# Making the quarter sums of W0 in the buffer of a unit that is already split, with GpSimd's queue for their writes and for the B rows

## What was changed

In pair 0 the sums were made ahead of the split of the unit that uses them (products Q5, P6, Q4, P7; the operand loaded again beside its addend). Now they are made one product earlier, in place, in the buffer of a unit that has just been split: A21 is added to A11 after P1's unit, A22 to that sum after Q5's, A12 to that after P6's, and A21 to A22 after Q3's. The result is written to `w0_made`, by GpSimd's queue instead of ScalarE's, and pair 0 loads it from there as the other pairs do. The B rows are loaded by GpSimd's queue instead of SyncE's. In the seam SyncE's order is new, two of the steps at which parts are formed come one step earlier, and in the second layer VectorE's `sum_t` comes after `lo_y`.

```diff
-    def summed(j, p):
-        return j == 0 and p in (Q5, P6, Q4, P7)
+    def grows(j, p):
+        return j == 0 and p in (P1, Q5, P6, Q3)
+    MADE_BY = {Q5: P1, P6: Q5, Q4: P6, P7: Q3}
...
         if j == NP - 1:
-            return unit(j, ENDS[quarter], 3) + (5, 5, 4, 6)[quarter]
+            return unit(j, ENDS[quarter], 3) + (5, 5, 3, 5)[quarter]
...
     ring = [("w", 0)]
     for n in range(NU):
+        if n > 0 and grows(*at[n][:2]):
+            ring.append(("+", n))
         if n + 1 < NU:
             ring.append(("w", n + 1))
-            if summed(*at[n + 1][:2]):
-                ring.append(("+", n + 1))
+        if n == 0:
+            ring.append(("+", 0))
         ring.extend(("x", pp, g) for pp, g in fills_at.get(n, ()) if pp % 7 in FORMED)
...
# SyncE, wait_free(e), ahead of a load into a ring buffer
                 if kind == "w":
                     sp.wait_ge(w_lo_done, n + 1)
-                    if summed(*at[n][:2]):
+                    if grows(*at[n][:2]):
                         wait_saved(sp, n)
# SyncE, load_w(n)
-                if p in (P6, Q4):
-                    wait_saved(sp, unit(0, Q5 if p == P6 else P6, q))
-                load_raw(place_of["w", n], (a11, a12, a11, w0_made[0, v], a22, w0_made[1, v], a21)[p])
-                if summed(j, p):
-                    load_raw(place_of["+", n], (None, None, a21, a22, None, a12, a22)[p])
+                if j == 0 and p in MADE_BY:
+                    wait_saved(sp, unit(0, MADE_BY[p], q))
+                load_raw(place_of["w", n], (quarter(0, 0, c, g), quarter(0, 1, c, g), w0_made[0, v], w0_made[1, v],
+                                            quarter(1, 1, c, g), w0_made[3, v], w0_made[2, v])[p])
+            def load_added(n):
+                p, q = at[n][1:]
+                c, g = ORDER[q]
+                load_raw(place_of["+", n], quarter(*{P1: (1, 0), Q5: (1, 1), P6: (0, 1), Q3: (1, 0)}[p], c, g))
# SyncE, step n
+                    if n > 1 and grows(*at[n - 1][:2]):
+                        load_added(n - 1)
                     load_w(n)
+                    if n == 1:
+                        load_added(0)
...
-                for t in range(8 * NP):
-                    if n == (step_after(b_last(t - 1) - 1) if t > 0 else 0):
-                        load_b(t)
# SyncE, the seam
-            keep_y(NP - 1, Y22, 0)
-            keep_y(NP - 1, Y12, 0)
             load_r(0, E_P1, 2, weight)
             load_t(0, 2, weight)
             load_t(0, 3, weight)
+            keep_y(NP - 1, Y22, 0)
+            keep_y(NP - 1, Y12, 0)
+            load_r(0, E_Q3, 1, weight)
+            load_r(0, E_Q3, 2, weight)
+            load_y(0, E_Q5)
+            load_r(0, E_P1, 3, weight)
             keep_y(NP - 1, Y22, 1)
-            load_r(0, E_P1, 3, weight)
-            load_y(0, E_Q5)
             keep_y(NP - 1, Y12, 1)
+            load_r(0, E_Q3, 3, weight)
             store_parts(NP - 1, Y22)
             load_r(0, E_Q3, 0, weight)
-            load_r(0, E_Q3, 1, weight)
-            load_r(0, E_Q3, 2, weight)
+            load_y(0, E_Q3)
             store_parts(NP - 1, Y12)
# GpSimd, step n
+            def save_w(n):
+                p, q = at[n][1:]
+                c, g = ORDER[q]
+                pool.wait_ge(w_summed, n_summed[n])
...             # for Q5's diagonal units the identity is added here
+                pool.dma_start(w0_made[{P1: 0, Q5: 1, Q3: 2, P6: 3}[p], 2 * c + g], raw_of("w", n)[:, :]
+                               ).then_inc(w_saved[place_of["w", n] % 4], 16)
...
-                elif plus_i(*at[n]):
+                elif plus_i(*at[n][1:]):
                     add_i_to_w(n)
+                if n > 0 and grows(*at[n - 1][:2]):
+                    save_w(n - 1)
                 for t in range(8 * NP):
-                    if t % 8 in (4, 5) and n == b_last(t - 1):
-                        add_b(t)
+                    if n == (b_last(t - 1) if t > 0 else 0):
+                        load_b(t)
# ScalarE, hi_w(n)
-                elif sums:
-                    act.wait_ge(w_summed, n_summed[n])
-                if sums:
-                    act.dma_start(w0_made[(None, None, 0, 1, None, 3, 2)[p], 2 * c + g], raw_of("w", n)[:, :]
-                                  ).then_inc(w_saved[place_of["w", n] % 4], 16)
# VectorE
             def sum_w(n):
-                wait_loaded(dve, "w", n)
                 wait_loaded(dve, "+", n)
+                dve.wait_ge(w_lo_done, n + 1)
...             # step n
                 if n > 0:
                     lo_w(n)
-                if n + 1 < NU and summed(*at[n + 1][:2]):
-                    sum_w(n + 1)
+                if n > 0 and grows(*at[n][:2]):
+                    sum_w(n)
...             # in step 0 behind the split of x
+                if n == 0:
+                    sum_w(0)
# VectorE, second layer, step v
                 if v < NV:
                     lo_k(b, p, i)
-                    if p in (E_P1, E_Q3, E_P2):
-                        sum_t(b, p, i)
...
+                if v < NV and p in (E_P1, E_Q3, E_P2):
+                    sum_t(b, p, i)
                 part(NU + v)
```

More of the change, by code:

```diff
@@ L118, in cond_resid_kernel, with plus_i, sum_plus_i @@
     b_at = {b_last(t): t for t in range(8 * NP)}
-    def summed(j, p):
-        return j == 0 and p in (Q5, P6, Q4, P7)
-    def plus_i(j, p, q):
-        return ORDER[q] in ((0, 0), (1, 1)) and (p in (P1, Q3) or (j == 0 and p in (Q5, P6, P7)))
+    def grows(j, p):
+        return j == 0 and p in (P1, Q5, P6, Q3)
+    def plus_i(p, q):
+        return p in (P1, Q3) and ORDER[q] in ((0, 0), (1, 1))
+    def sum_plus_i(j, p, q):
+        return j == 0 and p == Q5 and ORDER[q] in ((0, 0), (1, 1))
+    MADE_BY = {Q5: P1, P6: Q5, Q4: P6, P7: Q3}
     def xa_count(pp):
@@ L142, in cond_resid_kernel @@
     for n in range(NU):
+        if n > 0 and grows(*at[n][:2]):
+            ring.append(("+", n))
         if n + 1 < NU:
             ring.append(("w", n + 1))
-            if summed(*at[n + 1][:2]):
-                ring.append(("+", n + 1))
+        if n == 0:
+            ring.append(("+", 0))
         ring.extend(("x", pp, g) for pp, g in fills_at.get(n, ()) if pp % 7 in FORMED)
     place_of = {key: e for e, key in enumerate(ring)}
-    n_summed = list(itertools.accumulate(int(summed(*at[n][:2])) for n in range(NU)))
-    n_plus_i = list(itertools.accumulate(int(plus_i(*at[n])) for n in range(NU)))
+    n_summed = list(itertools.accumulate(int(grows(*at[n][:2])) for n in range(NU)))
+    n_plus_i = list(itertools.accumulate(int(plus_i(*at[n][1:])) for n in range(NU)))
+    n_sum_plus_i = list(itertools.accumulate(int(sum_plus_i(*at[n])) for n in range(NU)))
     def saves_before(n):
         return sum(1 for e in range(place_of["w", n] % 4, place_of["w", n] + 1, 4)
-                   if ring[e][0] == "w" and summed(*at[ring[e][1]][:2]))
+                   if ring[e][0] == "w" and grows(*at[ring[e][1]][:2]))
     def freed_at(e):
         kind, n = ring[e][:2]
-        return n if kind == "w" else n - 1 if kind == "+" else fill_step(n, ring[e][2])
+        return fill_step(n, ring[e][2]) if kind == "x" else n
     def step_after(d):
@@ L235, in cond_resid_kernel @@
         w_plus_i = sem("w_plus_i")
+        w_sum_plus_i = sem("w_sum_plus_i")
         w_saved = [sem(f"w_saved{i}") for i in range(4)]
@@ L419, in load_a @@
                              lora_a_cols[bass.ds(lora, 1)].rearrange("l p e -> (l p) e")).then_inc(a_loaded, 16)
[L421 to L429, removed]
             def place(j, quarter):
@@ L576, in _ @@
                     store_o(b - 1, E_Q4, 0)
-                load_r(b, E_Q3, 3, weight)
+                if b > 0:
+                    load_r(b, E_Q3, 3, weight)
                 load_r(b, E_P2, 0, weight)
-                load_y(b, E_Q3)
                 if b > 0:
+                    load_y(b, E_Q3)
                     store_o(b - 1, E_Q4, 1)
@@ L625, in add_i_to_w @@
             def add_i_to_w(n):
[L627 to L630, removed]
+                wait_loaded(pool, "w", n)
                 tile = diagonal(raw_of("w", n))
@@ L633, in add_i_to_w, with load_b @@
                                         ).then_inc(w_plus_i, 1)
-            def add_b(t):
+            def save_w(n):
+                p, q = at[n][1:]
+                c, g = ORDER[q]
+                pool.wait_ge(w_summed, n_summed[n])
+                if sum_plus_i(*at[n]):
+                    tile = diagonal(raw_of("w", n))
+                    nc.gpsimd.tensor_tensor(tile, tile, eye[:, :].unsqueeze(1).broadcast_to([P, UK, P]), ALU.add
+                                            ).then_inc(w_sum_plus_i, 1)
+                    pool.wait_ge(w_sum_plus_i, n_sum_plus_i[n])
+                pool.dma_start(w0_made[{P1: 0, Q5: 1, Q3: 2, P6: 3}[p], 2 * c + g], raw_of("w", n)[:, :]
+                               ).then_inc(w_saved[place_of["w", n] % 4], 16)
+            def load_b(t):
```

(24 more changed lines are left out.)

## What the kernel has to compute

```python
def layer0(x, ids, W0, bias, A, B):              # x (8, 512, 2048), W0 (2048, 2048)
    r = einsum('bsd,od->bso', x, W0) + bias
    h = einsum('bsd,brd->bsr', x, A[ids])        # rank 16
    return r + einsum('bsr,bor->bso', h, B[ids])
x = x + layer0(x, ids_lora, W0, bias, A, B)
x = x + einsum('bsi,boi->bso', x, W1[ids_weight])  # W1 (8, 2048, 2048)
```

## Where the time went without the edit

| what | value |
|---|---|
| time, median of 3 runs | 2601.25 us (2600.53 to 2601.36) |
| the profiled execution | 2602.39 us, span 2600.7 us |
| TensorE busy | 2540.9 us (98%), 11136 matmuls, mean granted clock 0.991 |
| VectorE busy | 1659.5 us (64%) |
| ScalarE busy | 971.6 us (37%) |
| GpSimd busy | 141.0 us (5%) |
| DMA | 600.58 MB, mean 231 GB/s |
| low part of a W0 unit, VectorE | 2291 ns |
| high part of a W0 unit, ScalarE | 1912 ns |
| load of 1 MB of W0, issue to landing, median | 7.0 us |
| load of 1 MB of a made sum, median | 5.0 us |

### Profiler output for the unedited kernel

The page is one execution under the profiler, slowest core; times in us unless marked ns, Lnnn a source line. Parts: engine busy times, 40 slices in busy tenths (PEclk is TensorE's granted clock), DMA queues, the critical chain, the costliest instruction groups (busy, mean ns, idle before and its releaser), DMA issues.

```text
span 2600.7 us, 26693 instructions
## 1 busy us (share of the span) xinstructions
PE 2540.9 (98%) x11136; PEld 2098.7 (81%) x11136; DVE 1659.5 (64%) x970; ACT 971.6 (37%) x631; POOL 141.0 (5%) x117
## 2 busy tenths in 40 slices
PE   8989799999999999999997999999999999999999
PEld 6878588888888888888886888888888888888887
DVE  4556664555545655455566777767767776776774
ACT  4222233222232322323224454454535445454542
POOL 0000010000000000000000100101010010101000
PEclk9999899999999999999998999999999999999999
DMA  6686785566555665556567886959678695967854
GB/s 250 230 301 243 283 318 199 194 224 208 187 202 181 225 208 186 215 172 222 184 211 258 253 283 186 350 157 303 230 229 289 181 355 160 294 239 222 296 176 132
DMA packets 134269, 600.58 MB, mean 231 GB/s; under 512 B 13445, under 2 KB 30981, under 8 KB 82181
## 3 DMA queue, kind: packets, MB, share of 16 engines
q1 hardware_dynamic: 108016, 538.03, 56.6%
q0 software_dynamic: 23680, 44.05, 9.6%
q10 hardware_dynamic: 2452, 16.79, 1.6%
HBM read 489.76 MB, written 109.05 MB: 230 GB/s over the span
## 4 chain that ended last, share of the span: by engine, by line
PE 89%; DMA 5%; DVE 3%; ACT 1%; issue 1%; SPq 1%; ACTq 0%; DVEq 0%; POOLq 0%
PE ps L1299 15%; PE ps L1301 15%; PE ps L1302 15%; PE ps L1206 14%; PE ps L1207 14%; PE ps L1208 14%; DMA raw<-in_x_units 1%; PE ps L1216 1%; DMA w_made<-raw 1%; PE ps L1160 1%; PE ps L1159 1%; DMA b_in<-in_lora_b_rows 1%; DMA y_in<-y_parts 1%; DMA y_parts<-u 1%; DVE xa L919 0%
## 5 line engine op out<-in xcount | busy, mean ns | idle before, releaser
L1299 PE MATMUL ps<-w_hi,yc_hi 128*128 128x512 f32 x1792 | 698.9, 390 | 15.1 <-ACT c L873 12.0
L1206 PE MATMUL ps<-x_hi,w_hi 128*128 128x512 f32 x1776 | 693.6, 391 | 11.8 <-DVE x_lo L924 7.9
L1301 PE MATMUL ps<-w_lo,yc_hi 128*128 128x512 f32 x1792 | 698.6, 390 | 0.0
L1302 PE MATMUL ps<-w_hi,yc_lo 128*128 128x512 f32 x1792 | 698.4, 390 | 0.0
L1207 PE MATMUL ps<-x_lo,w_hi 128*128 128x512 f32 x1776 | 693.2, 390 | 0.0
L1208 PE MATMUL ps<-x_hi,w_lo 128*128 128x512 f32 x1776 | 692.9, 390 | 0.0
L900 DVE TENSOR_TENSOR w_lo<-raw,w_hi 128x2048 fp32r<-128x2048 f32 x111 | 254.1, 2291 | 295.7 <-ACT w_hi L709 295.5
L709 ACT CAST w_hi<-raw 128x2048 fp32r<-128x2048 f32 x111 | 212.1, 1912 | 521.9 <-PE ps L1208 282.9
L1299 PEld LDWEIGHTS ps<-w_hi,yc_hi 128*128 128x128 f32 x1792 | 337.5, 188 | 85.8 <-issue 15.8
L1206 PEld LDWEIGHTS ps<-x_hi,w_hi 128*128 128x128 f32 x1776 | 334.8, 189 | 82.4 <-issue 11.9
L1302 PEld LDWEIGHTS ps<-w_hi,yc_lo 128*128 128x128 f32 x1792 | 337.3, 188 | 70.2
(11 more groups left out here) (76 smaller groups left out, 1451.4 us busy)
## 6 DMA issues: line engine op xcount, KB each, us to landing
k_raw<-in_weight_units SPq DMA_DIRECT2D x76, 1024.0 KB, 6.9
raw<-in_base_units SPq DMA_DIRECT2D x71, 1024.0 KB, 7.0
raw<-w_made SPq DMA_DIRECT2D x56, 1024.0 KB, 5.0
y_in<-y_parts SPq DMA_DIRECT2D x112, 512.0 KB, 6.9
raw<-in_weight_units SPq DMA_DIRECT2D x52, 1024.0 KB, 7.0
xa<-in_x_units SPq DMA_DIRECT2D x39, 1024.0 KB, 6.4
raw<-in_x_units SPq DMA_DIRECT2D x32, 1024.0 KB, 6.7
T<-in_weight_units SPq DMA_DIRECT2D x32, 1024.0 KB, 11.3
```

Source lines behind the costliest of these rows:

```text
L1206: nc.tensor.matmul(bank, wh[:, r, o], xh[:, r, :], start=first, stop=False, skip_group_check=True)
L1299: nc.tensor.matmul(bank, yh[:, k, s], kh[:, r, :], start=(starts and r == 0), stop=False, skip_group_check=True)
L1301: nc.tensor.matmul(bank, yh[:, k, s], kl[:, r, :], start=False, stop=False, skip_group_check=True)
L1302: mm = nc.tensor.matmul(bank, yl[:, k, s], kh[:, r, :], start=False, stop=(stops and r == UK - 1), skip_group_check=True)
```

## Measured

About level: a run takes 0.15% more time than it did.

The changed kernel takes 2605.09 us (median of 20 runs, 2600.55 to 2608.0); the kernel before took 2601.1 us in 20 runs beside it (2597.79 to 2603.86). The ratio is 1.0015, with a 95% interval of 1.0008 to 1.0021: 4 us slower, where a gain of 15 us, to 2586 us, was forecast.

A forecast was written before the change was run, and what follows sets the result against it. TensorE's matmul stream was taken to bound the kernel. The terms: 2601 - 23 (near 278 us) - 4 (130 to 195 us) - 10 (seam) + 22 (P1) = 2586 us, range 2556 to 2610.

The forecast's parts named there:

- TensorE bounds the kernel: Whole kernel: time is TensorE's matmul stream at 4.43 per us plus what it loses in a few places, as missing matmuls.
- The seam: Seam: parts formed a step earlier and loads filling gaps gain about 10 us; Y12's store still waits behind other transfers.
- The loss in P1: First 90 us: P1 now sums and writes; three links of write, load and split lose 12 to 30 us, taken as 22.
- a loss of 8.8 us between 130 and 195 us: Pair 0, 130 to 195 us: 39 matmuls short, 8.8 us, of which perhaps 4 us go.
- the loss of 23 us near 278 us: Pair 0, 260 to 325 us: 103 matmuls short, 23 us, taken to go whole, as Q4 and P7 no longer sum.
- B rows no longer stand behind waits for a write: Pair 0, SyncE's queue: B rows freed of waits for a write; named among the things removed, without its own size.
- The way to the other side: Crowded start: GpSimd's writes take 12 us each, P1 loses 45 us, seam gives nothing: 2619 us; slower by over 0.2%: 0.21.

## Looking back

### Why the prediction was wrong

The change is three changes, and their effects nearly cancel (matmuls that are missing against TensorE's full rate of 4.43 per us are called lost time below): the seam's new order gives 15.3 us (alone it took 2585.85 us against 2601.12), the B rows on GpSimd's queue give 10.9 us more (both together 2574.93 us), and the new way of making the sums of W0 takes 30.2 us (2605.1 us). The main cause of the measured outcome is that last part. In the changed kernel the largest price in it is the ring buffer that is held through the write: with the buffer free at the sum, at the same bytes and on the same queue, the kernel took 2581.25 us, 23.8 us less.

Point by point:

- TensorE bounds the kernel, and its missing matmuls are the price. This held. Counted in two stretches, they give 3.4 us of difference, and the profiled spans differ by 3.7.
- The seam was put at a gain of about 10 us. It measured 15.3. The mechanism was right, the size low: TensorE's wait of 12 us for the stores of Y12 went whole, and with it the time at the lower clock behind it. Before, the 15 us from 1410 us had a mean granted clock of 0.54, near the lower of the two levels, 1.2 of 2.4 GHz; with the seam's order alone the whole seam from 1340 to 1480 us has 1.00. The Trainium skill, page "TensorE: Matmul & The Clock Gate", Part 1 (the clock gate), says that the throttled state is the default and that activity releases it; by that rule, these rows agree: the clock is down behind the wait and up where there is none.
- The loss in P1 was put at 22 us. The mechanism was right and the size near: against the kernel before, the first 120 us lack 68 matmuls, 15.3 us; against the kernel that differs by the new sums alone they lack 92, 20.8 us. The chain there is the one that was argued: sum, write (from 25.08 us, 4.17 us long), load of a unit (4.89 us), GpSimd's addition of the identity, the next write (from 35.52 us, 8.17 us long), load. That second write began 6.2 us after its sum was made, because GpSimd's program has the addition ahead of it, as was foreseen.
- Of a loss of 8.8 us between 130 and 195 us, 4 us were forecast to go. From 120 to 180 us 37 matmuls or 8.4 us came back against the kernel before. In the stretch from 130 to 195 us itself nothing did (249 matmuls before, 247 after), since the new wait of 9.2 us, from 186 to 195 us, falls in its end.
- The step that failed is that the loss of 23 us near 278 us goes, and nothing comes in its place. From 180 to 360 us, the stretch that holds it, the changed kernel has 637 matmuls where the kernel before has 685: 10.8 us more are lost there, not 23 fewer. That Q4 and P7 no longer sum was taken as the removal of the ring's trouble, and P1 as the only place where it comes up again. But Q5, P6 and Q3 sum as well, by the same chain as P1, and they fill the ring with operands of x on top. The sum now comes behind the split, so a buffer goes through load, split, sum and write before it can be loaded again. Against the kernel that differs by the new sums alone, the same stretch lacks 86 matmuls, 19.4 us. TensorE has two waits for x in it, of 9.2 and 12.6 us. The trace shows the first behind a load of x that stands behind a write, behind a sum, behind the load of its addend, behind another write, and the second behind a load of x that was issued when a write of 6.35 us had landed. What the change takes away from the stalled stretch was counted, and the new chain was followed in P1 only.
- About 8 of those 23 us did go, and not by the sums. With the old sums left and only the B rows taken out of SyncE's queue, the stretch from 180 to 360 us gained 37 matmuls (8.4 us) and the kernel 10.9 us. With the B rows put back into SyncE's queue in the changed kernel it lost 11.6 us, and the longest wait for the adapter's `h_rows` was 13.8 us again, against 5.1. The prediction names this effect, that B rows no longer stand behind waits for a write, inside its 23 us; the changed kernel has it, and the new sums take more. VectorE splits the B rows in program order with the work on h, so a B row that lands late delays h; and before, SyncE stood 16.4 us once until it might load a B row, with the ring's loads behind it.
- The 19 us between forecast and measurement are so not one miss. The stretch from 180 to 360 us came out 34 us worse than forecast, and the seam, P1 and the stretch behind P1 each 4 to 7 us better.
- The way to the other side that was named, writes of 12 us in a crowded start and no gain at the seam, is not what happened: the start cost no more than was forecast, the seam gave more, and the loss came behind P1.

That the writes go through GpSimd's queue explains little of the loss, as far as the traces show. A write of 1 MB landed in 4.5 us in the median from GpSimd's queue, in 5.7 us from ScalarE's in the kernel before. The Trainium skill, page "Trainium Kernel Development and Optimization", section "Key Constraints", says of DMAs from SyncE, ScalarE and GpSimd that they run on the same 16 DMA engines and interleave; the two medians show no price for GpSimd's queue, though other transfers were in flight beside them in each kernel. What changes with the queue is which waits a transfer stands behind: that is the 11 us of the B rows. The writes it started sooner: from GpSimd, 12 of 16 began 0.3 us after their sum was made and the latest 6.2 us after it. From ScalarE, before, the first 15 began 4.5 us after it in the median, and one 18.9 us after it: its sum was made by 241.6 us, ScalarE's program stood at a B row until 258.6, and the write began at 260.48. No run moved the writes alone.

Traffic is a second cause. With the buffer free at the sum, writing a quarter of each block instead of all gave another 13.3 us, and a wait of 11.3 us for x fell to 0.9. That run also frees `w_hi` and the reader of the written block sooner; ScalarE, which fills `w_hi`, shows no wait for a write in the first 340 us even with the whole writes.

What stays open: the run with the buffer free at the sum takes the hold away as a whole, and with it the later start of all loads behind it in SyncE's order; it does not tell which of its products gives how much. The old sums hold their buffer through the write too: with them, and the rest of the change in place, SyncE waited 180.5 us for writes in the first 340 us, against 216.7 us in the changed kernel. No run frees the buffer there, so 23.8 us is what the hold costs in the changed kernel, and how much of the 30.2 us is added hold is not shown. Nor was another order of SyncE's loads tried, with x ahead of the unit that waits. Between the kernel with the buffer free at the sum (2581.25 us) and the one with the old sums (2574.93 us) are 6.3 us. The addend's load, for which VectorE now waits in program order ahead of the next split (7.06 us from 164.9 us on), may be in them; no run took that alone. At the seam the new order of SyncE, the earlier parts and the later `sum_t` were taken together.

### What to carry to other kernels

When a step moves to a later point of a buffer's life, add up the whole life of the buffer (load, split, sum, write) and do it for every stage that gets the step, not only for the first: here the loss in P1 was foreseen, and the stretch with the products behind it lost 11 us where a gain of 23 was forecast. Then see what stands behind the held buffer in the loader's program: here the loads of x had a free buffer and were issued late all the same. A change that holds several parts should be priced part by part; here -15.3, -10.9 and +30.2 us stood behind a difference of 4. And a small transfer that something urgent waits for should not stand in a queue whose program order has long waits for other things, nor bring its own wait into a queue that feeds everything else.

### What was not expected of the hardware

The load of the same 1 MB of x took 6.99 us in the changed kernel and 14.78 us in the one whose ring buffer comes free at the sum, with the same bytes in all. Over the 60 us around, the DMA engines' share hardly tells them apart: 0.74 and 0.78. Over the flight of the load itself it does, and so do the GB/s, 313 and 389:

```profile
242.00:250.00 8.00, 1.26 (x6) 0.72 (x4) 2.26 (x2) 0.00 (x0) 1.78 (x2) 0.90 0.80 313
```

```profile
207.00:223.00 16.00, 11.11 (x50) 8.86 (x48) 6.02 (x5) 1.91 (x1) 2.94 (x4) 1.00 1.02 389
```

In the second, a load of 1 MB, a write of 1 MB and a B row were issued within 1.1 us of the load of x, and they landed in 10.1, 10.0 and 13.9 us. So for a load that is waited for, read the share over its own flight and look at what was issued beside it; a mean over a stage hides it. (The share is a mean of packet times over 16 engines and can come out a little above 1.)
